# Two small constant tensors of a graph network loaded as lines and spread by products with ones

**Profile.** The page is one execution under the profiler, slowest core; times in us unless marked ns, Lnnn a source line. Parts: engine busy times, 40 slices in busy tenths (PEclk is TensorE's granted clock), DMA queues, the critical chain, the costliest instruction groups (busy, mean ns, idle before and its releaser), DMA issues.

```text
span 631.2 us, 12195 instructions
## 1 busy us (share of the span) xinstructions
PE 617.6 (98%) x4254; PEld 573.8 (91%) x4254; DVE 535.4 (85%) x1374; ACT 314.1 (50%) x648; POOL 363.2 (58%) x457
## 2 busy tenths in 40 slices
PE   7999999999999999999999999999999999999995
PEld 6898999999999999999999999999999999999984
DVE  6689888897989889798897888888788897888886
ACT  3554364555536545364554536545364554636534
POOL 3647274683837648284683737648284683834742
PEclk9999999999999999999999999999999999999998
DMA  8601201304031040400304022040400404020001
GB/s 273 219 35 62 74 0 43 126 2 167 2 110 58 1 168 2 166 3 32 137 1 168 1 88 82 2 168 1 159 9 19 150 1 167 2 79 22 35 1 68
DMA packets 12494, 45.74 MB, mean 72 GB/s; under 512 B 1552, under 2 KB 3600, under 8 KB 10384
## 3 DMA queue, kind: packets, MB, share of 16 engines
q1 hardware_dynamic: 11744, 44.18, 19.5%
q10 hardware_dynamic: 688, 0.79, 0.3%
HBM read 36.57 MB, written 8.39 MB: 71 GB/s over the span
## 4 chain that ended last, share of the span: by engine, by line
PE 88%; DVE 6%; DMA 1%; ACT 1%; POOL 1%; issue 1%; SPq 1%; POOLq 0%; DVEq 0%; ACTq 0%
PE bank L339 40%; PE bank L383 13%; PE bank L307 7%; PE bank L385 7%; PE bank L328 4%; PE bank L323 4%; PE bank L324 4%; PE bank L456 2%; PE bank L459 2%; PE bank L455 2%; PE bank L443 2%; DVE p_lo L721 1%; DMA xt<-in_x_t_dram 1%; DVE shared L777 1%; PE bank L396 1%
## 5 line engine op out<-in xcount | busy, mean ns | idle before, releaser
L339 PE MATMUL bank<-y_hi,alpha_hi 128*128 128x256 f32 (+1 forms) x512 | 144.8, 283 | 1.0 <-POOL alpha_lo L1089 0.7
L339 PE MATMUL bank<-y_hi,alpha_lo 128*128 128x256 f32 (+1 forms) x512 | 144.6, 282 | 0.0
L339 PE MATMUL bank<-y_lo,alpha_hi 128*128 128x256 f32 x512 | 144.2, 282 | 0.0
L1033 POOL TENSOR_SCALAR var<-mv 128x2 f32<-128x2 f32 x64 | 18.7, 293 | 174.3 <-DVE mv L874 158.5
L339 PEld LDWEIGHTS bank<-y_hi,alpha_hi 128*128 128x128 f32 x512 | 97.4, 190 | 2.9 <-DVE y_lo L721 0.9
L339 PEld LDWEIGHTS bank<-y_hi,alpha_lo 128*128 128x128 f32 x512 | 97.1, 190 | 0.6
L339 PEld LDWEIGHTS bank<-y_lo,alpha_hi 128*128 128x128 f32 x512 | 97.4, 190 | 0.0
L1089 POOL TENSOR_TENSOR alpha_lo<-alpha,alpha_hi 128x512 fp32r<-128x512 f32 x60 | 92.9, 1549 | 5.0
L607 ACT ACTIVATE xw<-bank 128x256 f32<-128x256 f32 x64 | 24.5, 382 | 120.2 <-PE bank L383 118.3
L339 PE MATMUL bank<-v_hi,p_hi 128*128 128x258 f32 x256 | 74.8, 292 | 0.2 <-DVE p_lo L721 0.2
L339 PE MATMUL bank<-v_hi,p_lo 128*128 128x258 f32 x256 | 72.4, 283 | 0.0
(11 more groups left out here) (132 smaller groups left out, 1802.6 us busy)
## 6 DMA issues: line engine op xcount, KB each, us to landing
adj_sb<-in_adj_t_dram SPq DMA_DIRECT2D x16, 1024.0 KB, 6.1
x_sb<-in_x_dram SPq DMA_DIRECT2D x16, 512.0 KB, 4.9
xt<-in_x_t_dram SPq DMA_DIRECT2D x15, 512.0 KB, 7.2
out_dram<-shared SPq DMA_DIRECT2D x15, 512.0 KB, 2.9
shared<-in_w_all_dram ACTq DMA_DIRECT2D x2, 256.0 KB, 4.2
xt<-in_x_t_dram SPq DMA_DIRECT2D x2, 256.0 KB, 3.5
out_dram<-shared SPq DMA_DIRECT2D x2, 256.0 KB, 2.4
x_bv<-in_bk_dram SPq DMA_DIRECT2D x1, 384.0 KB, 7.2
```

The costliest lines, as they stand in the source:

```text
L339: last = pe.matmul(dst[:, 0:y.shape[-1]], a[:, j, nodes(t)], y[:, j, :], start=(j == 0 and n == 0), stop=(j == T - 1 and n == 2))
```

**Starting point.**

| what | us |
|---|---|
| median of 3 runs | 633.79 (632.45 to 634.31) |
| profiled execution, its own time | 632.94 |
| profiled execution, span | 631.2 |
| TensorE (PE) busy | 617.6 (98%) |
| VectorE (DVE) busy | 535.4 (85%) |
| GpSimd (POOL) busy | 363.2 (58%) |
| ScalarE (ACT) busy | 314.1 (50%) |

**Task.**

```python
# x (16, 512, 256), adj (16, 512, 512); K = 3 weights Wk, D = 256
def L0(X, A, Wv, bv, aw, ab, Wk, bk):
    Xw = X @ Wv + bv
    sj, si = Xw @ aw[:d, 0], Xw @ aw[d:, 0]
    e = leaky_relu(sj[:, None, :] + si[:, :, None] + ab[0], 0.2)
    alpha = A * exp(e)
    transition = alpha / (sum(alpha, -1) + 1e-12)
    H = 0; Xk = X
    for k in range(3):
        H = H + Xk @ Wk[k] + bk[k]
        Xk = transition @ Xk
    return relu(H)
def L1(x, adj, Wq, bq, Wk, bk, Wv, bv):
    q, k, v = x @ Wq.T + bq, x @ Wk.T + bk, x @ Wv.T + bv
    w = adj * exp(q @ k.T)
    return (w / sum(w, 2)) @ v
x = layernorm(x + L0(x, adj, ...))
x = layernorm(x + L1(x, adj, ...))
```

**Change tried.** The attention vector and the rows of `bk` are no longer broadcast to 128 partitions by their transfers. `aw` is loaded as one line of 512 numbers, as the first issue of ScalarE's queue, and `bk` as three lines of 256. TensorE multiplies them by ones, one product each, into PSUM banks; VectorE reads `aw` from the bank, and ScalarE copies the sum of the `bk` rows into `u0_bias`. The low part of W0 moves from GpSimd to VectorE, and the transposes ahead of the first product are 8, not 14.

```diff
-    WARM_UPS = 14
+    WARM_UPS = 8
...
-        aw_row = stage(2 * D)
+        aw_line = stage(2 * D)[0:1, :]
...
-        bk0_rows = x1_bv_flat[:, 0:3 * D]
+        bk0_lines = x1_bv_flat[0:3, 0:E]
+        ones = x1_bv_flat[0:3, T * D - P:T * D]
...
+        AW_SPREAD, BK0_SPREAD = ps[7], ps[5]
...
@@ SyncE
-            load(aw_row, aw.to_broadcast([P, 2 * D]), wa_loaded)
             load(w_raw[:, :, 2 * D:3 * D], w0_all[0].rearrange("(p c) n -> p c n", c=C), w0_loaded)
-            load(bk0_rows, bk0.to_broadcast([P, 3 * D]), bk0_loaded)
@@ TensorE, xw
+                        elif at.is_step(-2) and t == 2 and n == 0:
+                            pe.wait_ge(setup_step, layer0_steps)
+                        elif at.is_step(-2) and t == 3 and n == 0:
+                            pe.wait_ge(bias_step, 1)
@@ TensorE, first_step
                     pe.transpose(XW0S[3][:, 0:P], ident[:, :], ident[:, :])
+                pe.wait_ge(aw_loaded, 16)
+                pe.matmul(AW_SPREAD[:, 0:2 * D], ones[0:1, :], aw_line, start=True, stop=True).then_inc(aw_spread, 1)
...
+                pe.wait_ge(bk0_loaded, 16)
+                pe.matmul(BK0_SPREAD[:, 0:E], ones, bk0_lines, start=True, stop=True).then_inc(bk0_spread, 1)
                 xw(at, range(T), ("w0s",))
@@ ScalarE
                     xw_tile(0)
+                    if at.is_step(-2):
+                        act.wait_ge(bk0_spread, 1)
+                        act.activation(u0_bias[:, :], BK0_SPREAD[:, 0:E], ACT.Copy).then_inc(bias_step, 1)
                     xw_tile(1)
...
+            load(aw_line, aw, aw_loaded)
             for c in range(C):
                 load(w_raw[:, c, 0:2 * D].rearrange("p (k n) -> p k n", k=2), both[:, c, :, :], w12_loaded[c])
             load(wv0_raw, wv0.rearrange("(p c) n -> p c n", c=C), wa_loaded)
+            act.wait_ge(consts_made, 4)
+            load(x1_bv_flat[0:3, 0:D], bk0.rearrange("o (k d) -> (o k) d", k=3), bk0_loaded)
@@ VectorE
-            dve.wait_ge(wa_loaded, 16 * 2)
+            dve.wait_ge(wa_loaded, 16)
+            dve.wait_ge(aw_spread, 1)
...
-                dve.scalar_tensor_tensor(dots[:, n, :], row, 1.0, aw_row[:, half * D:(half + 1) * D],
+                dve.scalar_tensor_tensor(dots[:, n, :], row, 1.0, AW_SPREAD[:, half * D:(half + 1) * D],
...
+            dve.wait_ge(w0_hi_made, 1)
+            w0 = slice(2 * D, 3 * D)
+            split_lo(w_lo[:, :, w0], w_raw[:, :, w0], w_hi[:, :, w0]).then_inc(w0_split, 1)
             dve.wait_ge(ab_loaded, 16 * 2)
...
-            dve.wait_ge(bias_step, 3)
+            dve.wait_ge(bias_step, 1)
@@ GpSimd
+            pool.memset(ones, 1.0)
+            pool.memset(bk0_lines, 0.0)
...
-            pool.wait_ge(w0_hi_made, 1)
-            w0 = slice(2 * D, 3 * D)
-            pool.tensor_tensor(w_lo[:, :, w0], w_raw[:, :, w0], plain(w_hi[:, :, w0]), ALU.subtract).then_inc(w0_split, 1)
-            pool.memset(u0_bias[:, D:E], 0.0).then_inc(bias_step, 1)
-            pool.wait_ge(bk0_loaded, 16)
-            pool.tensor_tensor(u0_bias[:, 0:D], bk0_rows[:, 0:D], bk0_rows[:, D:2 * D], ALU.add).then_inc(bias_step, 1)
-            pool.wait_ge(bias_step, 2)
-            pool.tensor_tensor(u0_bias[:, 0:D], u0_bias[:, 0:D], bk0_rows[:, 2 * D:3 * D], ALU.add).then_inc(bias_step, 1)
```

More of the change, by code:

```diff
@@ L147, in gnn_two_layer_kernel @@
         xt0_loaded, ab_loaded, bk0_loaded = sem("xt0_loaded"), sem("ab_loaded"), sem("bk0_loaded")
+        aw_loaded, aw_spread, bk0_spread = sem("aw_loaded"), sem("aw_spread"), sem("bk0_spread")
         wqk_loaded, w1_loaded = sem("wqk_loaded"), sem("w1_loaded")
@@ L190, in gnn_two_layer_kernel @@
         passed = sem("passed")
+        layer0_steps = 2 * C + 4
         block = ctx.enter_context(nc.Block())
@@ L744, in _ @@
             split_lo(w_lo[:, :, wa], w_raw[:, :, wa], w_hi[:, :, wa]).then_inc(wa_split, 1)
+            dve.wait_ge(w0_hi_made, 1)
+            w0 = slice(2 * D, 3 * D)
+            split_lo(w_lo[:, :, w0], w_raw[:, :, w0], w_hi[:, :, w0]).then_inc(w0_split, 1)
             dve.wait_ge(ab_loaded, 16 * 2)
             for half in range(2):
-                dve.scalar_tensor_tensor(dots[:, len(wanted) + half, :], bv0_row, 1.0, aw_row[:, half * D:(half + 1) * D],
+                dve.scalar_tensor_tensor(dots[:, len(wanted) + half, :], bv0_row, 1.0, AW_SPREAD[:, half * D:(half + 1) * D],
                                          ALU.mult, ALU.mult, accum_out=bv0_dots[:, half:half + 1]).then_inc(setup_step, 1)
@@ L750, in _ @@
             dve.tensor_tensor(bv0_dots[:, 2:3], bv0_dots[:, 0:1], bv0_dots[:, 1:2], ALU.add).then_inc(setup_step, 1)
-            layer0_steps = len(wanted) + 4
             dve.wait_ge(setup_step, layer0_steps - 1)
-            dve.wait_ge(bias_step, 3)
+            dve.wait_ge(bias_step, 1)
             dve.tensor_tensor(u0_bias[:, D:D + 1], bv0_dots[:, 2:3], ab_col, ALU.add).then_inc(setup_step, 1)
```

**Effect.** Change in run time: +0.2%.

The changed kernel takes 634.89 us (median of 22 runs, 633.97 to 636.00) against 633.54 us (22 runs, 632.36 to 635.19). The ratio is 1.002, 95% interval 1.0012 to 1.0028: slower by 0.2%. The profiled execution took 635.05 us with a span of 633.3 us, 2.1 us longer than before's.

The account below looks back on a forecast made before the run. GpSimd's x^T chain bounds the second step's start, then TensorE's own chain: 5.1 + 0.4 + 9.0 + 0.5 + 0.5 + 0.65 = 16.2 us against 17.32, 1.1 us won, so 632.7 us, range 631.3 to 634.6.

Parts of the forecast that it names:

- the 9.0 us from the first of these products to the last product of W0: TensorE's chain in the fill, from the first W1/W2 product to the last W0 product, counted as 9.0 us.
- The rival that came true: In the fill, half of 24 products at slow pace: 2.4 us lost, 1.3 net, 635.1 us; no own chance, slower 0.07.
- the 1.1 us won: At the head of the second step, TensorE starts at 16.2 us against 17.32: 1.1 us, 0.2% of the time.
- a first product of 730 ns against a median of 395: Sign for the slow-TensorE case, in the fill: the first product's 730 ns against 395 showed TensorE still slow then.
- GpSimd's low part of graph 1's x^T: Limit before the second step's products: GpSimd's passes end at 17.28 us, TensorE waits 0.83 us; afterwards done near 14.5 us.
- the landing 2 to 4 us earlier: In the fill, the x^T transfer behind the two removed broadcasts of 256 and 384 KB lands 2 to 4 us earlier.
- nothing changes after 17 us: Past the fill nothing changes and TensorE is 98% busy, so a microsecond won should reach the end as one.
- si at 15.5 us: Start of the si transposes in the fill, after the terms 5.1 + 0.4 + 9.0 + 0.5 + 0.5 us.
- The first product was 0.77 us later than forecast: Start of the W1/W2 products: 5.1 us before, plus about 0.4 us for one more DMA issue ahead of W12.
- said to sit in a wait: The `aw` spread on TensorE in the fill was placed in a wait, with no term of its own in the sum.
- The spread of `bk`: Added TensorE work in the fill: at most 0.67 us by the wide plain products of line 307, counted as 0.5.
- the sum counted 0.65 us: Term for the si transposes on TensorE, last before the second step's products: 0.65 us.

Follow-up runs that it names:

- changed, 16 transposes, spread behind: Changed kernel with 16 transposes in place of 8 and the spread of `aw` moved behind the first four W1/W2 products: 634.24 us, ratio 1.0009.
- changed, 8 transposes, spread behind: Changed kernel, still 8 transposes, with the spread of `aw` moved behind the first four W1/W2 products: 637.77 us (4 runs), ratio 1.005.

**Why the prediction was wrong.**

**Main cause.** The kernel became slower because TensorE comes up to full speed late. Before, the 24 products of x^T with W1 and W2 run at 0.23 us each from the second on (5.7 us into the span). In the changed kernel's profiled execution twelve of them, up to 11.2 us, run at 0.43 us, and the 24 take 2.30 us longer.

**The step that failed.** The prediction took the 9.0 us from the first of these products to the last product of W0 over from the kernel before, unchanged, and left the half clock out of its sum and its range. In the changed kernel that stretch took 11.37 us (8.22 for the 24 products, 3.15 for W0, the spread of `bk` between them not counted).

Two parts of the change make the clock late. With 8 transposes for 14 as the only edit to the kernel before, the products ran at 0.43 us until 11.5 us in the one profile there is. With 14 transposes put back into the changed kernel, one profiled execution had full speed from the first product (span 631.5) and another half speed until about 10.7 us (span 633.6), and 15 of 22 times in two series were of the slow group: there the one-row spread of `aw` stands between the transposes and the products. Putting four one-row products there in the kernel before gave 634.50 us, eight more transposes in their stead 632.94 us, and the kernel before itself 633.61 us on that chip. How the clock decides was not measured further.

The Trainium skill, TensorE: Matmul & The Clock Gate, "Part 1: The HAM clock gate", says that the array runs at half its clock until it has been busy for a while, and that the same kernel's count of slow products varies from run to run, since the watch does not start with the kernel. This case's traces agree: the one kernel with 14 transposes had no slow product at 6.3 us in one execution and about eight from 7.2 us on in the other. The Trainium skill, TensorE: Matmul & The Clock Gate, "Part 4: PE-mode transpose", says transpose-mode work does not count as busy in the same way. By that rule more transposes would bring nothing. Here 14 transposes alone were followed by a spread at full speed in one execution, and 22 for 14 left the kernel at 632.94 us against 634.50 with one-row products, so in this case the measurement decides for the transposes.

**The rival that came true.** The prediction named this as the strongest way to the other side, half speed in half the products, and the mechanism was right: twelve of 24 products, 2.4 us gross against 2.30 measured. That the total fits too, 635.1 us against 634.89, is partly luck. Its net of 1.3 us rests on the 1.1 us won, which did not come; and what it met is one of several measures: the medians are 1.35 us apart, those of a second series on one chip 1.73 (633.19 and 634.92 us), the two profiled executions 2.1 (632.94 and 635.05 us). What failed was the rival's weight: it got no chance of its own, and its time lay above the stated range of 631.3 to 634.6. Its sign was weak as well. It read from a first product of 730 ns against a median of 395 that TensorE was still slow then, which is right, but with 22 transposes the first product took 687 ns too, so such a row does not say how near the limit the transposes are. The prediction also did not ask what a one-row product in the gap would do.

**The limit behind the limit.** The prediction took GpSimd's low part of graph 1's x^T, done at 17.28 us, as what sets the end, and forecast the landing 2 to 4 us earlier and the pass done near 14.5 us. Both were right: 3.0 us, and 14.54 us. It also held that nothing changes after 17 us, and that failed. The 0.83 us wait in front of that product was not the only path into the step. From the si transposes a chain of ScalarE, VectorE and GpSimd work makes the alpha tiles of graph 0, and it takes 9.0 us before and after (15.84 to 24.86, 18.46 to 27.50). The first aggregation of step -1 needs those tiles. Before, it started at 24.23 us and the last of them came while it ran:

```profile
23.87 0.99 DVE L721 TENSOR_TENSOR alpha_lo<-alpha,alpha_hi 128x512 fp32r<-128x512 f32 x1 [0.70 <-ACT alpha_hi L655]
...
24.23 0.37 PE L339 MATMUL bank<-y_hi,alpha_hi 128*128 128x258 f32 x1
```

After, TensorE waits for the last tile until 27.70 us. So time won at the head of step -1 reaches the end only as far as si allows. All profiled executions with si later than before's fit one line, span = 631.2 + (si start - 15.84) - 0.55:

| kernel | si at, us | span by the line | span |
|---|---|---|---|
| before | 15.84 | | 631.2 |
| changed, 14 transposes, early clock | 16.68 | 631.5 | 631.5 |
| changed, 16 transposes, spread behind | 17.50 | 632.3 | 632.3 |
| before, 8 transposes | 17.53 | 632.3 | 632.3 |
| changed, second profile | 17.91 | 632.7 | 632.7 |
| changed | 18.46 | 633.3 | 633.3 |
| changed, 14 transposes, late clock | 18.87 | 633.7 | 633.6 |
| changed, 8 transposes, spread behind | 21.31 | 636.1 | 636.0 |

The 0.55 us is fitted to these rows; it is read as slack that the alpha chain had before. The prediction's terms put si at 15.5 us, 0.34 earlier. Carried on by the line, an estimate that no run tests, that would have allowed 0.9 of the 1.1 us; so this path alone would have cost the forecast some 0.2 us, and the rest was lost because si came later and not earlier. An earlier si alone won nothing: with four one-row products added to the kernel before, si came at 15.45 us in the profiled execution, the head of step -1 still waited for GpSimd until 17.45 us, and the span stayed 631.2.

**The terms.** Even with the clock up from the first product (14 transposes put back, the early execution), the changed kernel's span is 0.3 us over before's, not 1.1 under. The sum had the si transposes at 15.5 us; there they came at 16.68. The first product was 0.77 us later than forecast (6.27 for 5.5): ScalarE could start on the first W1/W2 chunk only at 5.49 us, and the spread of `aw`, said to sit in a wait, ran until 6.3. In the changed kernel as it is, ScalarE started on that chunk at 5.10 and not at 4.44, and the first product started 0.82 us later than before, not 0.4. Part of that differs from one execution to the next: ScalarE started at 4.44 to 4.86 us in the four profiles with the old loads and at 5.10 to 5.52 in the six with the new, about 0.7 us later on average. The spread of `bk` cost 0.63 us, not 0.5. For the si transposes the sum counted 0.65 us; the head of step -1 followed them after 0.41 (18.46 to 18.87 us). In that early execution VectorE, said to have room, made its last bias element in 0.92 us, not the 0.16 of before, beside a GpSimd pass, and u0 was 0.76 us behind the last product, not 0.5; in the changed kernel as it is the two took 0.16 and 0.52.

**What to carry to other kernels.**

Transposes ahead of the first products are part of the kernel's clock, not filler: judge them by the spacing of the products behind them, keep work on all 128 rows going up to the first product, and measure several executions before a one-row product goes between them, which here left the clock late in 15 of 22. Give such a risk a chance of its own and a place in the range. Before a wait is priced at its full length, follow every other path into the same stage; here the tiles that start from si had 0.55 us of slack, so with si 0.8 us or more later, moving the transfer by 3.0 us won nothing.

**What the runs showed of the hardware.**

- The profile's views print a granted clock of 1.00 in stretches at the start of a kernel where 512-column products come every 0.43 us, because the trace's list of clock levels begins only with the rise (5.64 us before, 11.30 us in the changed kernel). Half speed there is seen in the spacing of the products.
- One kernel can have two profiles: the changed kernel with 14 transposes had spans of 631.5 and 633.6 us, and its times lay in two groups about 2 us apart. A single profile there would have confirmed a wrong theory.
- 14 transposes can be enough to bring the clock up: a spread right behind them ran at full speed in one execution and at half in another of the same kernel.
- A product of one row and 512 plain float32 columns took 1.05 us at full speed and 2.0 us at half.
- With two broadcasts of 640 KB in all taken out of the queue ahead of it, a 512 KB transfer was issued 1.1 us earlier (3.41 for 4.52) and its data used 3.0 us earlier (10.52 for 13.50); in the other profiles with the new loads that use began at 10.51 to 11.42 us.
